# Band mask of the windowed attention written by two half-height tile products instead of two full ones

## The diff under test

The band table loses its second version (the one for the first block of a sequence, whose 32 keys ahead do not exist) and gets 32 columns that blot out those keys. A second identity table holds a 64 x 64 identity four times. Each mask is now a product over 64 rows (those of head `e`) and 128 output columns. Both masks stand directly ahead of the scores, behind the second turned blocks and the strips. In units with an even number two small products of 64 x 64 and 32 columns, one for each head, are added.

```diff
-        band = sb("band", [P, 2, 4 * KEYS], BF16)
+        band = sb("band", [P, 4 * KEYS + WIN], BF16)
+        ident2 = sb("ident2", [P, P], BF16)
...
-                def mask(kb, e, pe=pe):
-                    pe.matmul(wide[0][:, e * CH:e * CH + 4 * KEYS], identb[:, :], band[:, 1 if kb % 2 else 0, :],
+                def mask(e, pe=pe):
+                    es = slice(e * DH, (e + 1) * DH)
+                    pe.matmul(wide[0][:, e * CH:e * CH + 4 * KEYS], ident2[es, :], band[es, 0:4 * KEYS],
                               start=True, stop=False, skip_group_check=True)
+
+                def no_keys_before(pe=pe):
+                    for e in range(2):
+                        es = slice(e * DH, (e + 1) * DH)
+                        pe.matmul(wide[0][0:BLK, e * CH:e * CH + WIN], identb[es, es], band[es, 4 * KEYS:],
+                                  start=False, stop=False, skip_group_check=True)
...
                     if d and before == 5:
                         turn(UD, kd, 1)
-                    if b:
-                        pe.wait_ge(S["exp_done"], ONE + UB)
-                        mask(kb, 0)
                     if d and before != 5:
                         turn(UD, kd, 1)
-                    if b:
-                        pe.wait_ge(S["kn_done"], ONE + UB + 1)
-                        mask(kb, 1)
                     if a and j % 2 and before != 5:
                         strips(U, b)
                     if b:
+                        pe.wait_ge(S["exp_done"], ONE + UB)
+                        mask(0)
+                        pe.wait_ge(S["kn_done"], ONE + UB + 1)
+                        mask(1)
+                        if kb % 2 == 0:
+                            no_keys_before()
                         for m in range(4):
...
-    m0 = np.where(seen & ((k >= 0) | (np.arange(P)[:, None] >= BLK)), 0.0, NEG)
-    t["band"] = np.stack([np.concatenate([m0, m, m, m], 1), np.concatenate([m] * 4, 1)], 1).astype(bf).copy()
+    t["band"] = np.concatenate([np.concatenate([m] * 4, 1), np.where(k < 0, NEG, 0.0)[:, :WIN].repeat(P, 0)], 1).astype(bf).copy()
+    t["ident2"] = np.tile(np.eye(BLK), (2, 2)).astype(bf)
```

More of the change, by code:

```diff
@@ L740, in _ @@
                     load_wo(0, p)
-                for dst, src in ((rot[:, :, :], c["rot"]), (band[:, :, :], c["band"]), (head_of[:, :], c["head_of"]),
+                for dst, src in ((rot[:, :, :], c["rot"]), (band[:, :], c["band"]), (ident2[:, :], c["ident2"]), (head_of[:, :], c["head_of"]),
                                  (prs[:, 0, 0, :].rearrange("p (s f) -> p s f", s=4), c["take"]),
@@ L852, in _ @@
                 ln_pe(pe, ln_call, lambda k: xT[:, cs(k)])
-                pe.wait_ge(S["const_ld"], ONE + 80 * (rep + 1))
+                pe.wait_ge(S["const_ld"], ONE + 96 * (rep + 1))
                 pe.wait_ge(S["take_set"], ONE + rep + 1)
@@ L1200, in _ @@
                 ln_dve(dve, ln_call, lambda k: xT[:, cs(k)], lambda k: y[:, cs(k)], each=shift)
-                dve.wait_ge(S["const_ld"], ONE + 80 * (rep + 1))
+                dve.wait_ge(S["const_ld"], ONE + 96 * (rep + 1))
                 dve.tensor_copy(take[:, :, :], prs[:, 0, 0, :].rearrange("p (s f) -> p s f", s=4)).then_inc(S["take_set"], 1)
```

## The program it belongs to

```python
DEPTH, HEADS, DIM_HEAD, WINDOW = 6, 16, 64, 32
for i in range(DEPTH):
    x = attn_layer(shift_tokens(x), Wqkv[i], q_scale[i], k_scale[i], Wo[i]) + x
    x = ffn_layer(shift_tokens(x), ln_g[i], ln_b[i], W1[i], b1[i], W2[i], b2[i]) + x

def attn_layer(x, Wqkv, qs, ksc, Wo):
    ...                       # q, k: l2norm, scale, rotary; v
    out = local_attention(q, k, v)
    ...
    return out @ Wo

def local_attention(q, k, v):
    ...                       # windows of 32 queries; keys of the window and of the one before
    mask = (it < jb) | (it > jb + w) | (jb == -1)
    sim = jnp.einsum('bhwie,bhwje->bhwij', bq, bk2) * QK_SCALE
    sim = jnp.where(mask, -jnp.finfo(sim.dtype).max, sim)
    attn = jax.nn.softmax(sim, -1)
    out = jnp.einsum('bhwij,bhwje->bhwie', attn, bv2)
```

## Where the time went without the edit

| what | value |
|---|---|
| time, median of 3 runs | 4343.72 us (4342.0 to 4356.32) |
| span of the profiled execution | 4346.1 us |
| TensorE matmul busy | 4064.4 us, 94%, 43089 instructions |
| TensorE weight load busy | 2420.0 us, 56% |
| VectorE busy | 3363.2 us, 77% |
| ScalarE busy | 3107.2 us, 71% |
| GpSimd busy | 1800.6 us, 41% |
| TensorE clock in the 40 slices of the span | 9 tenths or more in all but the first two slices and two or three in the middle |

### Its profile

One profiled execution on the slowest core, in us unless ns is written; L12 is line 12 of the kernel. 1 busy time (PEld: TensorE's weight loads), 2 busy tenths in 40 slices (PEclk: granted clock), 3 DMA queues, 4 the chain that ended last, 5 costly groups with the idle time before them and its releaser, 6 DMA issues. The chain is left out here.

```text
span 4346.1 us, 111762 instructions
## 1 busy us (share of the span) xinstructions
PE 4064.4 (94%) x43089; PEld 2420.0 (56%) x43089; DVE 3363.2 (77%) x4981; ACT 3107.2 (71%) x7032; POOL 1800.6 (41%) x1071
## 2 busy tenths in 40 slices
PE   7997999999999999999967589999999999999998
PEld 3443555555556555655536445565565555555554
DVE  5774888888888888888735478888888888888885
ACT  3555777777777777777762267777777778777776
POOL 3112444444444444444404534444444444444442
PEclk7998999999999999999985689999999999999999
DMA  2212444444443444444300044444434444444342
GB/s 44 31 21 75 95 111 102 106 96 101 106 107 92 112 107 96 107 104 101 74 10 3 3 107 108 101 97 109 110 90 112 103 98 100 104 105 110 92 100 54
DMA packets 232515, 380.70 MB, mean 88 GB/s; under 512 B 59364, under 2 KB 122336, under 8 KB 231688
## 3 DMA queue, kind: packets, MB, share of 16 engines
q1 hardware_dynamic: 231560, 372.20, 36.8%
q10 hardware_dynamic: 384, 0.79, 0.1%
HBM read 39.22 MB, written 1.05 MB: 9 GB/s over the span
## 5 line engine op out<-in xcount | busy, mean ns | idle before, releaser
L835 POOL TENSOR_TENSOR b_prob<-b_prob,b_rinv 128x768 f32<-128x768 f32 x384 | 565.1, 1472 | 1772.0 <-DVE b_rinv L1276 1772.0
L841 POOL TENSOR_TENSOR b_prc<-b_prc,b_sws 128x1024 f32<-128x1024 f32 x384 | 908.9, 2367 | 71.4 <-DMA b_sws<-b_prs 71.4
L1138 ACT ACTIVATE b_prob<-ps,b_nmx 128x96 f32<-128x96 f32 x3072 | 751.5, 363 | 0.0
L1211 DVE SCALAR_TENSOR_TENSOR b_prc<-ps,b_qks,b_rot 128x512 f32<-128x512 f32 x768 | 570.9, 743 | 12.8 <-ACT b_sq L1099 12.1
L1213 DVE SCALAR_TENSOR_TENSOR b_prs<-ps,b_qks,b_rot 128x512 f32<-128x512 f32 x768 | 569.8, 742 | 0.0
L1257 DVE TENSOR_TENSOR b_prc<-b_prc,ps 128x512 f32<-128x512 f32 x384 | 263.7, 687 | 355.9 <-PE ps L942 280.2
L1074 ACT ACTIVATE b_pT<-ps 128x512 f32<-128x512 f32 x724 | 435.5, 601 | 133.3 <-PE ps L879 133.2
L879 PEld LDWEIGHTS ps<-ident,b_prob 128*128 128x128 f32 x3072 | 381.7, 141 | 221.3 <-ACT b_pT L1074 121.7
L879 PE MATMUL ps<-ident,b_prob 128*128 128x128 f32 x3072 | 462.3, 273 | 5.8 <-ACT b_pT L1074 5.7
L982 PE MATMUL ps<-b_wqkv,b_xs 128*128 128x256 f32 x1536 | 436.0, 406 | 1.7 <-DVE b_prs L1213 1.7
L1119 ACT ACTIVATE b_oT<-ps 128x512 f32<-128x512 f32 x384 | 226.9, 591 | 292.6 <-PE ps L899 292.6
(11 more groups left out here) (293 smaller groups left out, 7290.3 us busy)
## 6 DMA issues: line engine op xcount, KB each, us to landing
b_sws<-b_prs SPq DMA_DIRECT2D x1536, 128.0 KB, 2.3
b_vs<-b_va SPq DMA_DIRECT2D x384, 256.0 KB, 3.8
b_wqkv<-in_L_ffn_Wqkv SPq DMA_DIRECT2D x96, 192.0 KB, 3.5
b_xs<-y SPq DMA_DIRECT2D x126, 128.0 KB, 2.4
b_wo<-in_L_ffn_Wo SPq DMA_DIRECT2D x96, 64.0 KB, 3.2
b_xs<-y SPq DMA_DIRECT2D x42, 127.8 KB, 2.3
b_rot<-in_rot SPq DMA_DIRECT2D x2, 2048.0 KB, 7.9
b_w<-in_L_ffn_W SPq DMA_DIRECT2D x24, 170.5 KB
```

The lines of the kernel that those rows point to most:

```text
L835: pool.tensor_tensor(prob[:, r, :, P - KEYS:P], prob[:, r, :, P - KEYS:P], rinv[:, r % 2, :].rearrange("p (b a) -> p b a", a=1).broadcast_ ...
L841: pool.tensor_tensor(prc[:, r, :, :], prc[:, r, :, :], sws[:, r % 2, :, :], ALU.add)\
L1138: g = act.activation(prob[:, kb, i, P - KEYS:P], wide[0][:, e * CH + m * KEYS:e * CH + (m + 1) * KEYS], ACT.Exp, bias=nmx[:, kb % 2, i:i + 1])
L1211: dve.scalar_tensor_tensor(out=prc[:, r, i, :], in0=bank[i][:, :], scalar=scale, in1=rot[:, 2 * i, t], op0=ALU.mult, op1=ALU.mult)
```

## Measured

Slower: a run takes 0.56% more time than it did.

The changed kernel takes 4366.57 us (median of 13 runs) against 4343.72 us before (median of 13): 1.0056 times as long, 95% interval 1.0043 to 1.007, or +22.9 us. It is a small but clear loss. The profiled execution of after spans 4359.7 us.

What follows compares the result with a forecast made beforehand. TensorE was taken to bound the two stacks, almost without a gap. Longer odd and even units (+59 us), less 10 for masks already together, 20 for the key wait and about 7 for norm sums, net about +22: 4366 us, range 4322 to 4402.

Steps and rivals of the forecast that it cites:

- The mechanism that it named: In the stacks: old masks stood nearly free in TensorE's waits for ScalarE; the pair lies behind those waits; net about +22 us.
- Odd slots: Odd units: norm sums start unchanged, then 0.16 us of masks and about 0.1 us shape change before the scores: +0.25 us.
- the two half-height masks would run together: Mask pair on TensorE: half-height products on different array rows run together, costing about 0.16 us instead of 0.32.
- the two terms: Odd units' +0.25 us and even units' +0.1 us, over 168 units of each: +59 us.
- Even slots: Even units: one more change of tile shape and the extra 32-column products before the scores, +0.1 us.
- The rival that the prediction named: Shape changes free, transposes earlier: 0.1 us saved in each of 384 units, about 4305 us; faster by over 0.3%: 0.22.
- Slots with both masks together: The 48 units where both masks already stood together save 0.2 us each, -10 us.
- The wait for the keys in front of the masks: TensorE's wait for the keys, 39.3 us in 86 places, shrinks where odd units are longer: -20 us.
- The shorter wait for the norms: Earlier norm sums give back about 7 us.

## Looking back

### Why the prediction was right

The prediction, 4366 us, was met by 4366.57 us. The mechanism that it named holds in the odd slots; several other terms of its sum missed in both directions and cancel, so that the number fits within 1 us is luck.

In what follows a slot is the stretch of TensorE's program for one unit, and times in it are counted from the first turned blocks. "Stacks" is the time from the first scores to the last, both stacks together, in the profiled execution: 3502.8 us before, 20.7 us more after.

- **The main cause.** The prediction said that the old masks cost little where they stood, while the pair would stand in the open behind the waits. In odd slots this held. The norm sums start at 2.15 us with the masks ahead of them, without them, and with masks of 8 columns, because they wait for ScalarE's square; the scores behind them moved from 3.15 to 3.41 us. With full masks and nothing changed but their order, both behind the norm sums, the kernel became 45.3 us slower. The loss in the steady slots of the half layers is the open pair, 0.26 us in each odd slot, less 0.11 us that the even slot behind it gives back: 14 of the 20.7 us in the stacks.
- **How far this carries.** With the pair of half-height masks put ahead of the norm sums the odd slots lost nothing (scores at 3.14 us), and yet the kernel took 19.6 us more than before, 9.8 us by the stacks. So the place behind the norm sums accounts for about half of the loss by the stacks, and for about 7 of 23 us by the runs, put at an equal granted clock (4361.9 against 4369.0 us, and 4346.1 for the kernel before). The rest is partly the place of the first mask (full masks put side by side ahead of the norm sums: +7.0 us, barely clear of noise, and 5.4 us by the stacks) and partly the form of the products, half height with the extras: some 4 to 5 us, the 9.8 us less those 5.4.
- **Odd slots: +0.25 us forecast, +0.26 us measured.** The pair's 0.16 us and 0.1 us for the change of tile shape (the next products use another part of the array) are both in the trace. That the two half-height masks would run together held too: they take 0.26 us up to the scores, two full ones behind the norm sums 0.43 us. But the forecast counted 168 odd slots and 168 even ones. The 48 slots in which both masks stood together are all odd, so there are 144 odd and 192 even ones; with these counts the two terms come to 55 us instead of 59.
- **Even slots: a step that failed, +0.1 us forecast, 0.01 us measured up to the scores.** The forecast had the first mask hidden in TensorE's wait for ScalarE's copy, so that the later turned blocks would start no earlier without it. They start 0.16 us earlier (1.30 us after the first ones instead of 1.46), and this pays for the extra change of shape. The wait of 0.33 us shown in front of their weight load ended when the mask began, so the mask, and not only the wait, held the blocks. With masks of 8 columns in the old places they start at 1.32 us, and the scores at 1.90 us instead of 2.15: in even slots both full masks were open. All in all those short masks made the kernel only 21.6 us faster, of 120 us of mask time in TensorE's stream. The rival that the prediction named, turned blocks that start earlier and changes of shape that cost nothing, was right in its first half and wrong in its second: half-height masks put back one by one into the old places paid 0.10 to 0.15 us before and 0.1 us after each, and the kernel took 81.0 us more.
- **A term that was missing, -0.11 us in each steady even slot.** The output projection of the odd slot had waited 0.24 us for ScalarE's copy. In a longer odd slot the copy is in time, and the next scores come 0.11 us sooner. With the pair put ahead of the norm sums the odd slot's loss goes and this gain goes with it.
- **Slots with both masks together: -10 us forecast, 0 measured.** The forecast had the two masks run together and save 0.2 us in each of these 48 slots. In them the distance to the scores stayed at 5.64 us from the value projection (mean of 44 slots, four outliers of each trace left out). The two masks do not run together there after the change: the pair spans 0.61 us where it takes 0.34 us elsewhere. The second waits for the normalised keys, in both kernels.
- **The wait for the keys in front of the masks: -20 us forecast, -19.6 us measured** (39.3 us in the kernel before, 19.7 us after). That is idle time; how much of it shortened the kernel no run separates. The shorter wait for the norms, put at -7 us, was of the right kind: in the window from 500 to 2000 us the weight loads behind it waited 28.7 us before and 22.7 us after.
- **What stays open.** Of the 20.7 us lost in the stacks the steady slots (units 3 to 6 and 9 to 12 of the 16 of a half layer) hold (4 x 0.26 - 4 x 0.11) x 24 = 14 us; the other 6 us lie in the slots at the seams of the half layers, where TensorE waits for keys, norms and loads in turn. With the pair ahead of the norm sums the steady slots lost nothing and the seams all of the 9.8 us. Full masks in the same place lost 5.4 us in the stacks, so the form has a share; leaving out the 32-column extras with the masks behind the norm sums gave back 1 us. Why the seams lose was not isolated.

### What to carry to other kernels

A product on a gapless engine can still be free: look at what the next instruction waits for, and ask whether it would start earlier without the product. A wait shown in front of the next load does not settle it: here 0.33 us stood there, and the turned blocks still started 0.16 us earlier once the mask was gone. The cheapest test is to shrink the product to a few columns where it stands; here 98% of the columns were worth 22 of 120 us. In this kernel a half-height product alone cost 0.2 us more than a full one, 0.1 us or more on each side; beside its partner it saved 0.16 us, and where the neighbours had another shape than before, most of this was lost again. Whoever gathers two products to pair them up should gather them in front of a wait rather than behind it (two full masks: +7 us in front, +45 us behind), and should look at the irregular slots too: with the pair in front of the wait, all of the 9.8 us still lost in the stacks lay at the seams of the half layers.

### What the runs showed of the hardware

- A change of tile shape from 128x128 to 64x128 and back costs 0.10 to 0.15 us on the way in and 0.10 us on the way out, at a granted clock of 1.0: with half-height masks in the old places the mask starts 0.96 us after the key projection instead of 0.86, the second one 0.59 us after the turned blocks instead of 0.44, and the turned blocks 0.26 us after a mask instead of 0.16. 0.1 us is as much as 240 columns of a mask (384 columns take 0.16 us).
- In these traces a weight load is not hidden across a change of shape. In the kernel with half-height masks in the old places the load and the product start together, while the full mask's load ran 0.43 us ahead of its product (1240.11 and 1240.54 us in the kernel before). The timeline of weight loads with the half-height masks:

```profile
1237.97 0.09 PEld L885 LDWEIGHTS ps<-b_band,b_ident 64*128 64x128 bf16 x1 [0.76 <-issue]
1238.24 0.42 PEld L880 LDWEIGHTS ps<-ident,b_prob 128*128 128x128 f32 x4 [0.17 <-issue]
```

"TensorE: Matmul & The Clock Gate" of the Trainium skill says in its Part 2 that the engine pulls weight loads ahead of matmuls in flight when the row groups do not conflict or the load goes to the background weight buffer. The full masks agree with that (0.43 us ahead); the half-height ones, behind a change of shape, do not get it.
- Two products of 64 rows and 384 columns that write all 128 partitions of two different PSUM banks do run together: 0.34 us for both, 0.333 us for one.
